# The attention weight moved from the gathered rows into the one-hot matrix, in the second gather of a graph layer

## The diff under test

In the second gather VectorE makes each step's matrix with an operation of its own, which compares with the destination and multiplies by the weight. The gathered rows go to TensorE as they land; a 257th column of ones stands behind each row tile and gives the sum of the weights. ScalarE's scaling and the ring `GS` are gone. GpSimd now waits for the matmuls, and TensorE for the DMA.

```diff
--- before.py
+++ after.py
@@ -853,7 +853,7 @@
                 gated(pool, "pool", s_gs, t * RING + HALF * (n // HALF + 1))
             if n == HALF and ahead is not None:
                 indices(ahead, 1 - slot)
-            pool.indirect_dma_start(G[n][:, :], None, ztab, bass.IndirectOffsetOnAxis(
+            pool.indirect_dma_start(G[n], None, ztab, bass.IndirectOffsetOnAxis(
                 ap=idx[:, slot, first + n:first + n + 1], axis=0)).then_inc(s_row[n], 16)
 
     per = BATCH // RING
@@ -928,7 +928,7 @@
 
             @block.gpsimd
             def _(pool):
-                gather_rows(pool, gated, T, idx, G, ztab, s_gs, s_idx, s_row, TURNS)
+                gather_rows(pool, gated, T, idx, [g[:, :] for g in G], ztab, s_gs, s_idx, s_row, TURNS)
 
             @block.scalar
             def _(act):
@@ -1144,13 +1144,12 @@
         t = lambda name, shape, dt=F32: sb("w_" + name, shape, dt, at=ctx)
         H = 1
         NB = 2
-        G = [t(f"row{n}", [P, C]) for n in range(RING)]
-        GS = t("scaled", [P, RING, C + H])
+        G = [t(f"row{n}", [P, C + H]) for n in range(RING)]
         OH = t("onehot", [P, RING, P])
         idx = t("idx", [P, 2, BATCH], I32)
         ps = [pb(f"w_ps{n}", [P, C + H], ctx) for n in range(NB)]
         s_row = [sem(f"w_landed{n}") for n in range(RING)]
-        s_idx, s_gs, s_oh, s_mm, s_add, s_z = [sem("w_" + n) for n in ("idx", "scaled", "onehot", "mm", "added", "zero")]
+        s_idx, s_one, s_oh, s_mm, s_add, s_z = [sem("w_" + n) for n in ("idx", "ones", "weights", "mm", "added", "zero")]
         KVS, KV4, VS, wproj, bsum = [mix[n] for n in ("KVS", "KV4", "VS", "wproj", "bsum")]
         q, xt, res = t("q", [P, C]), t("x", [P, C]), t("res", [P, C])
         QF = t("QF", [P, FEAT])
@@ -1191,21 +1190,14 @@
 
             @block.gpsimd
             def _(pool):
-                gather_rows(pool, gated, T, idx, G, ztab, s_gs, s_idx, s_row, TURNS)
+                for g in G:
+                    pool.memset(g[:, C:C + H], 1.0).then_inc(s_one, 1)
+                gather_rows(pool, gated, T, idx, [g[:, 0:C] for g in G], ztab, s_mm, s_idx, s_row, TURNS)
 
             @block.scalar
             def _(act):
-                act.sem_inc(s_gs, RING)
                 act.sem_inc(s_f, 4)
                 act.sem_inc(s_f16, 1)
-
-                def scale(at, turn, n):
-                    m = n % RING
-                    if n % HALF == 0:
-
-                        gated(act, "act", s_mm, at + (n + HALF))
-                    gated(act, "act", s_row[m], turn * 16 + (n // RING * 16 + 16))
-                    act.activation(GS[:, m, 0:C], G[m][:, :], ACT.Copy, scale=T["ex"][:, bass.ds(at + n, 1), 0]).then_inc(s_gs, 1)
 
                 with act.Fori(0, TOK) as i:
                     for n in range(ROUND):
@@ -1221,7 +1213,6 @@
                             gated(act, "act", s_t, i * GR + GR)
                             act.copy(QF[:, HM * MAIN + HM * DM:FEAT].rearrange("p (h i) -> p h i", h=HM),
                                      q[:, :].rearrange("p (h d) -> p h d", h=HM)).then_inc(s_l, 1)
-                        scale(i * ROUND, i * 2, n)
                         if n - LAG in TURN:
                             g = TURN.index(n - LAG)
                             act.wait_ge(s_t, i * GR + (GR + g + 1))
@@ -1229,13 +1220,11 @@
                         if n == ROUND - 2:
                             act.wait_ge(s_yt, i + 2)
                             act.copy(yT[:, :, :].rearrange("p a c -> p (a c)"), pO[:, :]).then_inc(s_yc, 1)
-                with act.Fori(0, TAIL) as i:
-                    for n in range(RING):
-                        scale(i * RING + TOK * ROUND, i + TOK * 2, n)
 
             @block.tensor
             def _(pe):
                 pe.sem_inc(s_mm, RING)
+                pe.wait_ge(s_one, RING)
                 pe.sem_inc(s_t, GR)
                 pe.sem_inc(s_tc, 2)
                 pe.sem_inc(s_yo, 1)
@@ -1269,11 +1258,11 @@
                     m = n % RING
                     if n % HALF == 0:
 
-                        gated(pe, "pe", s_oh, turn * 4 + (2 * (n // HALF) + 2))
+                        gated(pe, "pe", s_oh, at + (n + HALF))
 
                     gated(pe, "pe", s_add, at + (n + 1))
-                    pe.wait_ge(s_gs, at + (RING + n + 1))
-                    pe.matmul(ps[n % NB][:, :], OH[:, m, :], GS[:, m, :], start=True, stop=True).then_inc(s_mm, 1)
+                    pe.wait_ge(s_row[m], turn * 16 + (n // RING * 16 + 16))
+                    pe.matmul(ps[n % NB][:, :], OH[:, m, :], G[m][:, :], start=True, stop=True).then_inc(s_mm, 1)
 
                 with pe.Fori(0, TOK) as i:
                     for n in range(ROUND):
@@ -1313,7 +1302,14 @@
                 dve.wait_ge(s_z, 2)
                 dve.sem_inc(s_add, NB)
 
-                match = lambda at, half: match_half(dve, s_mm, s_oh, OH, GS, numbers[:, :], T, H, at, half)
+                def match(at, half):
+
+                    dve.wait_ge(s_mm, at + (HALF * half + HALF))
+                    for n in range(HALF):
+                        step = at + (HALF * half + n)
+                        dve.tensor_scalar(OH[:, HALF * (half % 2) + n, :], numbers[:, :], T["dst_of"][:, bass.ds(step, 1)],
+                                          T["ex"][:, bass.ds(step, 1), 0], ALU.is_equal, ALU.mult).then_inc(s_oh, 1)
+
                 def query_features(i, part):
 
                     if part == 0:
```

## What the kernel has to compute

```python
def gat_layer(x, W, a_l, a_r, b, src, dst, num_nodes):   # called twice
    ...
    ex = jnp.exp(e - m[dst])                        # one weight per edge
    s = jax.ops.segment_sum(ex, dst, num_segments=num_nodes)
    alpha = ex / s[dst]
    msg = z[src] * alpha[:, :, None]
    out = jax.ops.segment_sum(msg, dst, num_segments=num_nodes)
    return out + b[None, :, :]

xn = _layernorm(x, axis=-1)
x = x + gnn(xn, src, dst, ...) + mix(xn[None], ...)[0]    # two gat_layers; linear attention over all nodes
x = x + ffn(_layernorm(x, axis=-1)[None], ...)[0]         # 8 experts
```

## Where the time went without the edit

| | |
|---|---|
| median of 3 runs | 7249.02 us (7209.46 to 7249.12) |
| profiled execution | 7203.58 us, span 7201.7 us |
| busy over the span | PE 78%, PEld 60%, DVE 53%, ACT 45%, POOL 51% |
| second gather | first matmul at 3981.7 us, last at 6001.0 us |
| busy in 5000 to 5800 us (800 us) | PE 662.2, DVE 481.3, ACT 433.9, POOL 608.7 us |
| granted TensorE clock there | 0.96 of full speed |

### Profiler output for the unedited kernel

The page is one execution under the profiler, slowest core; times in us unless marked ns, Lnnn a source line. Parts: engine busy times, 40 slices in busy tenths (PEclk is TensorE's granted clock), DMA queues, the critical chain, the costliest instruction groups (busy, mean ns, idle before and its releaser), DMA issues. The chain is left out here.

```text
span 7201.7 us, 137150 instructions
## 1 busy us (share of the span) xinstructions
PE 5613.0 (78%) x31736; PEld 4330.6 (60%) x31736; DVE 3794.8 (53%) x7149; ACT 3233.4 (45%) x7513; POOL 3691.6 (51%) x3773
## 2 busy tenths in 40 slices
PE   4565488887888888888554788888888885999999
PEld 2455256665666656565443565666666663888888
DVE  5688554545445555545577666556565654222222
ACT  3333254445444454544353455555555552333333
POOL 3554465555555565656274777777777772000000
PEclk8777576667666777766866999999999996999999
DMA  5333132222222332323343333343333333000000
GB/s 189 95 110 103 59 98 79 84 85 86 85 80 85 87 90 86 90 79 90 84 152 115 111 114 115 114 115 114 114 114 114 115 114 104 6 6 6 6 6 7
DMA packets 292082, 630.92 MB, mean 88 GB/s; under 512 B 80542, under 2 KB 159145, under 8 KB 291914
## 3 DMA queue, kind: packets, MB, share of 16 engines
q0 software_dynamic: 162080, 431.46, 21.1%
q1 hardware_dynamic: 116698, 196.26, 8.3%
q10 hardware_dynamic: 13264, 2.76, 0.5%
HBM read 582.80 MB, written 47.42 MB: 88 GB/s over the span
## 5 line engine op out<-in xcount | busy, mean ns | idle before, releaser
L856 POOL DMA_INDIRECT g_row<-ztab,g_idx x1616 | 1529.5, 946 | 893.0 <-issue 478.5
L856 POOL DMA_INDIRECT w_row<-ztab,w_idx x1616 | 1531.5, 948 | 486.0 <-issue 428.1
L1004 PE MATMUL g_ps<-g_scaled,g_onehot 128*128 128x258 f32 x3232 | 1357.1, 544 | 471.0 <-DVE acc L1069 244.3
L1276 PE MATMUL w_ps<-w_scaled,w_onehot 128*128 128x257 f32 x3232 | 1121.7, 439 | 353.7 <-ACT w_scaled L1208 240.6
L1069 DVE TENSOR_TENSOR acc<-acc,g_ps 128x258 f32 x1616 | 682.6, 422 | 1264.2 <-PE g_ps L1004 1161.6
L1004 PEld LDWEIGHTS g_ps<-g_scaled,g_onehot 128*128 128x128 f32 x3232 | 727.1, 256 | 962.1 <-ACT g_scaled L945 613.3
L1208 ACT ACTIVATE w_scaled<-w_row,ex 128x256 f32<-128x256 f32 x1616 | 813.9, 508 | 876.5 <-DMA w_row<-ztab,w_idx 873.2
L1352 DVE TENSOR_TENSOR acc<-acc,w_ps 128x257 f32 x1616 | 681.6, 422 | 761.9 <-PE w_ps L1276 682.5
L945 ACT ACTIVATE g_scaled<-g_row,ex 128x128 f32<-128x128 f32 x3232 | 997.5, 389 | 132.2 <-DMA g_row<-ztab,g_idx 99.5
L1276 PEld LDWEIGHTS w_ps<-w_scaled,w_onehot 128*128 128x128 f32 x3232 | 528.6, 202 | 678.1 <-ACT w_scaled L1208 544.8
L1013 PEld LDWEIGHTS g_pK<-g_v,g_KF 128*128 128x128 f32 x3136 | 659.9, 309 | 31.7
(11 more groups left out here) (374 smaller groups left out, 7220.5 us busy)
## 6 DMA issues: line engine op xcount, KB each, us to landing
l_loa<-src_lo_d SPq DMA_DIRECT2D x100, 512.0 KB
l_lob<-src_lo_d SPq DMA_DIRECT2D x100, 512.0 KB
g_row<-ztab,g_idx POOLq DMA_INDIRECT x1616, 2.8
w_row<-ztab,w_idx POOLq DMA_INDIRECT x1616, 2.8
xtab<-acc SPq DMA_DIRECT2D x1, 6400.0 KB, 28.9
ztab<-zs SPq DMA_DIRECT2D x50, 128.0 KB
g_x<-xtab SPq DMA_DIRECT2D x50, 128.0 KB
ztab<-z_zs SPq DMA_DIRECT2D x50, 128.0 KB, 1.7
```

The lines of the kernel that those rows point to most:

```text
L856: pool.indirect_dma_start(G[n][:, :], None, ztab, bass.IndirectOffsetOnAxis(ap=idx[:, slot, first + n:first + n + 1], axis=0)).then_inc(s_ ...
L1004: pe.matmul(ps[n % NB][:, :], OH[:, m, :], GS[:, m, :], start=True, stop=True).then_inc(s_mm, 1)
L1276: pe.matmul(ps[n % NB][:, :], OH[:, m, :], GS[:, m, :], start=True, stop=True).then_inc(s_mm, 1)
```

## Expected

GpSimd's row gathers were taken to bound the second gather: 1616 times 1.25 us unchanged, perhaps 2 us added for memsets, 0.5 us lost with the last scaling. Forecast 7238 us, between 7190 and 7280.

## On the chip

The kernel now needs 1.5% more time.

| | before | after |
|---|---|---|
| median of 4 runs | 7229.24 us (7171.09 to 7249.12) | 7332.05 us (7313.74 to 7345.28) |
| ratio, 95% interval | 1 | 1.0154 (1.0086 to 1.0222) |
| profiled execution, span | 7203.58 us, 7201.7 us | 7345.28 us, 7343.1 us |
| second gather, first to last matmul start | 3981.7 to 6001.0, 2019.3 us | 4003.5 to 6145.1, 2141.6 us |

The changed kernel is slower by about 1.5%; the medians lie 103 us apart. The profiled execution of the changed kernel was the longest of its four, so the two spans lie 141 us apart. Of these, 122.3 us are inside the second gather (2141.6 less 2019.3), the stage that the diff touches. The other 20 us were already there when it began, and 20 us is within what runs of one kernel differ by (7171 to 7249 us before).

A forecast was written before the change was run, and what follows sets the result against it.

The forecast's parts named there:

- GpSimd sets the pace before, at 1.25 us per step: In the second gather, GpSimd issuing one row gather after another was claimed to set the pace, 1.25 us per step.
- The price of the new operations: On VectorE in the second gather, eight small operations were put at 2.4 to 3.0 us, replacing 1.4 us.
- it fits because VectorE sat idle for 707.2 us: VectorE's extra 200 to 330 us in the second gather was claimed to fit its 707.2 us idle before additions.
- The step that failed: A late VectorE addition holds TensorE up to 1.6 us more per eight steps; the ring of 16 hides it.
- GpSimd's new wait: In the second gather, waiting on matmuls instead of scalings comes a microsecond or two later, with several microseconds to spare.
- The 2 us for sixteen memsets at the start of the stage: Sixteen small memsets at the start of the second gather were claimed to add perhaps 2 us.
- the shorter way past ScalarE: Removing ScalarE's scaling, 508 ns per step, shortens the way from landed row to matmul, not the pace of rows.
- The way to slower that was named: Eight operations stall additions; TensorE falls behind the gathers by 0.1 us per step, giving 7400 us; slower had chance 0.08.

## Looking back

### Why the prediction was wrong

The main cause: in the changed kernel VectorE does nothing but make weighted matrices for 2.64 us in every eight steps, where it had been 1.39 us (a compare of 1.22 and a copy of 0.17). TensorE has two PSUM tiles for its sums and stands still once both are full. Its waits for additions rose from 73.3 to 388.4 us in 1900 us, its clock fell to the 1.2 GHz level by the end of one of the longest of them (3.84 us), and the chain of TensorE and VectorE then needed 42.3 us for 32 steps that GpSimd fetches in 40. The chain became the pace of the stage, which grew from 2019.3 to 2141.6 us. With the same operations spread one by one between the additions, the changed kernel took 7215.36 us, 1.0017 of the kernel before timed beside it (0.9993 to 1.0042). Whether more PSUM tiles for the sums would have hidden the stretch as well was not tried.

Point by point:

- That GpSimd sets the pace before, at 1.25 us per step: held. With one compare for eight steps in place of the eight operations (the weights left out), or with the operations spread, rows went straight to TensorE and the stage took 2025.5 and 2021.3 us, the same as before.
- The price of the new operations, 2.4 to 3.0 us for eight: held, 2.64 us. Each is recorded at 402 ns, but they start 0.32 us apart. The Trainium skill, "VectorE: DVE Perf Modes", section "The TRN2 errata — SBUF-src ops pay a fixed extra latency per instruction", says of operations that read SBUF that one large tile pays the fixed cost once and many small ones each time. Here the tensor input lies in PSUM and the other operand in SBUF, and the traces show the same: 1024 elements in one operation took 1.22 us, in eight 2.64 us.
- That it fits because VectorE sat idle for 707.2 us: true of the total, and beside the point. With the operations spread VectorE was busy for 1396.56 of 1900 us, more than the 1316.74 of the slow kernel, and there was no loss.
- The step that failed: "An addition that comes late holds TensorE [...] for up to 1.6 us more per eight steps, against 10 us of gathering; the ring hides that." The ring did not hide it, and the hold was longer than 1.6 us. It had to be set against TensorE's own slack and not against the 10 us. Before, TensorE waited 1.19 us per eight steps for scaled rows (225.8 us in 1522 steps) and 0.39 us for additions (73.3 us). After, no wait for rows was left, but that for additions was 2.17 us per eight (388.4 us in 1429 steps), 1.8 us more. That is 0.6 us per eight beyond the waits that fell away, or 2.4 us per 32 steps; 32 steps took 2.1 us longer (42.3 in place of 40.2). A ring hides a lag that is made up before it is full. Here none was: additions started at least 7.2 us behind their gather's issue, and a ring of 32 rows in place of 16 left the time at 1.0153 of before and only made them later, 32.5 us in the median.
- Left out: the clock. The prediction took TensorE's durations as fixed. In the trace the granted clock was 0.50 from 4850 to 4852 us and on, when 3.84 us without a matmul had just ended. With 20 transposes of no use put into that pause the mean clock was 0.98 in place of 0.91, the stage 2070.0 us in place of 2141.6, and the kernel's ratio to before 1.0100 in place of 1.0154. So between a third of the loss (by the ratios, whose intervals overlap) and some 60% (71.6 of 122.3 us, by one profile of each) went through the clock; the rest is the waiting itself. The clock need not cost anything while GpSimd is the pace: with the operations spread it was 0.94, below the 0.96 of before, and the stage took 2021.3 us. The Trainium skill, "TensorE: Matmul & The Clock Gate", section "HAM oscillation — how this bites in real kernels", describes such a pattern, pauses between bursts after which each burst starts at the lower clock, with waits for DMA as the pause; here the pause is a wait for PSUM.
- GpSimd's new wait, on the matmul and not on the scaling, "with several microseconds to spare": wrong, since GpSimd waited 112.9 us in 1900, up to 5.7 us at a time; but this is the symptom and not the cause. With the operations spread, where the matmuls kept up, it cost nothing (29.5 us in 97 waits of 0.3 us, as short as those called issue).
- The 2 us for sixteen memsets at the start of the stage had no row behind them. They took 0.62 us together, which changes nothing in the sum.
- That the shorter way past ScalarE does not change the pace: true where GpSimd is the pace. Where TensorE and VectorE are, it counted: with the eight operations and ScalarE's copies kept the stage took 2232.1 us, 90.5 us more than the changed kernel. Whether that is the copy itself or its waiting by halves of the ring was not tried.
- The way to slower that was named, late additions through which TensorE falls behind the gathers by 0.1 us per step, is the one that came, with 0.076 us (122.3 by 1616). It had been given a chance of 0.08, and the range ended at 7280 us where 7332.05 were measured.

### What to carry to other kernels

When work moves onto an engine that also frees another's buffers, weigh the longest stretch in which it frees none, against how long those buffers last and against the idle time of the engine that waits; neither a low busy share nor a deep ring further up the chain answers that. If the new work comes in small pieces anyway, put them between the releases rather than in one block. And where TensorE is part of the pace, count a pause of it twice: as its length, and as the slower matmuls that may follow it.

### What the runs showed of the hardware

Two things were not expected. A VectorE operation of 128x128 float32 with PSUM input and two scalars from SBUF is recorded at 402 to 405 ns, and eight in a row start 0.32 us apart. And filling a pause of TensorE with work of no use, 2.35 us of transposes in every 32 steps, made the gather stage shorter, 2070.0 us in place of 2141.6 by one profile of each, as the granted clock rose from 0.91 to 0.98.
